# Expert layers in float32 on 32-column tiles, with each expert's output weighted and summed in memory

## The chip, the cores and the metric

The kernel runs on one core of one Trainium2 chip. The metric is the time of one execution on the device in microseconds (us). The core has five engines that run side by side and wait for each other through semaphores: TensorE (PE, matrix products; its weight loads are listed as PEld), VectorE (DVE), ScalarE (ACT), GpSimd (POOL) and SyncE (SP), which here only issues transfers (DMAs). TensorE writes its results to PSUM, eight banks of 128 partitions x 512 float32.

## The reference

The input is x, 2 x 1024 rows of 128 float32. The program computes four residual layers: attention with 16 heads of 8 (causal), a mixture of experts, attention with 16 heads of 64, and the same mixture of experts again. The change is in the mixture of experts:

```python
def _ffn(x, w1, w2, w3):
    return jax.nn.silu(x @ w1.T) * (x @ w3.T) @ w2.T
for i in range(sw1.shape[0]):            # 2 shared experts
    shared = shared + _ffn(xf, sw1[i], sw2[i], sw3[i])
logits = xf @ router_w.T + expert_bias   # 8 experts
rw, sel = jax.lax.top_k(logits, TOPK)    # TOPK = 2
rw = jax.nn.softmax(rw.astype(jnp.float32), axis=-1)
combine = jnp.einsum('tk,tke->te', rw, one_hot(sel, E))
def body(acc, ew):                       # scan over the 8 experts
    e1, e3, e2, cw = ew
    return acc + cw[:, None] * _ffn(xf, e1, e2, e3), None
out = out + shared
```

Every expert is computed for every row; `combine` is zero where a row did not choose it. The hidden size is 256, so an expert is 3 x 128 x 256 weights. x + this, on the layernorm of x, is the layer's result.

## The kernel before

`program` runs `attention_a`, `experts` ("e1"), `attention_b`, `experts` ("e2"). Each is a chain of blocks; at the end of a block all engines meet. X holds the rows (16 tiles of 128 rows). `layernorm_transposed` normalizes X and transposes it to `xh` (rounded to fp32r, a float32 form that TensorE takes in one pass) and `xl` (what the rounding left over), each 128 features x 2048 rows. Its `low` makes `xl` on DVE.

`experts` goes through ten experts (two shared, eight routed), and in each through 4 blocks of 512 rows. In its PE code:

- `up(i, w)`: half of the hidden units (128) of one block of rows, for both w1 and w3. Each product is three fp32r matmuls, `wh*xl + wl*xh + wh*xh` (lines 831 to 833), 512 columns each: six matmuls. w counts 16 such steps in a pair of experts. w1's product lands in PSUM bank w % 2, w3's in bank 2 + w % 2.
- ScalarE's `silu` (line 879) reads the first, DVE's `gate` (line 903) multiplies it with the second to G. `up` of step w + 2 waits for the gate of w, as it writes the same banks.
- ScalarE's `high` (line 883) rounds G to Gh, DVE's `low` (line 907) makes Gl = G - Gh.
- `down(i, first, n)`: the product with w2 over both halves, again three matmuls each (lines 845 to 847), into bank 4 + n % 2.
- DVE's `weigh` (line 917) multiplies it with `cw`, the routing weights of that expert spread over all 128 partitions (1.0 for the shared ones), to `tmp`; GpSimd adds `tmp` to `acc` (line 813).

So a unit of work (one block of 512 rows of one expert) is two `up` and one `down`: 18 matmuls of 512 columns, and there are 40 units in a stage. PE issues them as up, up, down, with `up` ahead. The experts run in pairs in a loop (`each_pair`: the first and the last pair written out, the others in a hardware loop).

Around that stands what follows. The weights of an expert, 384 KB, are loaded to `raw` (two buffers), and GpSimd splits them to `wh` and `wl` (lines 748, 750), about one expert ahead. The routing: PE makes the logits with 32 small matmuls (lines 855, 856), DVE picks the two largest in 19 small steps (`route`) strewn between its gates, ScalarE gives the exponential (line 894, with a table load before and one behind), PE transposes the result, DVE copies it to `cT` (line 980). SP stores `cT` to DRAM (line 791) and reads it back for each expert, spread over the partitions, with pieces of 512 bytes (line 794): `cw`, 1 MB, two buffers, so that a load waits until the expert before the last has been weighed (`tmp_ready`). At the end PE transposes `acc` (line 871), and DVE adds it to X (line 991).

Of the kernel before, what the change touches and what calls it, by code (L numbers as in the profile page):

```python
# [4 lines left out]
P = 128  # L5
B, S, E = 2, 1024, 128
N = B * S
# [58 lines left out]
def layernorm_transposed(nc, tag, X, xh, xl, ident, PS, meanwhile=None, nrm=None):  # L66
# [4 lines left out]
    with ExitStack() as c:  # L71
# [16 lines left out]
        def _(dve):  # L88
# [23 lines left out]
            for a in range(NT):  # L112
                ts(nrm[:, a, :], X[:, a, :], mean[:, a:a + 1], half[:, a:a + 1],
                   ALU.subtract, ALU.mult).then_inc(norm_ready, 1)
                if a % 4 == 3 and a > 4:
                    low(dve, a // 4 - 1)
            low(dve, 3)
# [583 lines left out]
def experts(nc, tag, X, xh, xl, PS, d, ident, cw_dram):  # L701

    WC = 3 * HID
    with ExitStack() as c:
# [7 lines left out]
        G = [sb(f"G{i}", [P, C], f32) for i in range(4)]  # L717
        Gh = [sb(f"Gh{i}", [P, C], f32r) for i in range(4)]
        Gl = [sb(f"Gl{i}", [P, C], f32r) for i in range(4)]
        tmp = [sb(f"tmp{i}", [P, C], f32) for i in range(2)]  # L720
        acc = sb("acc", [P, N], f32)
        h_ready, silu_ready, g_ready, gh_ready, gl_ready, y_ready, tmp_ready, acc_ready, w_hi, w_ready, tr, held = (
            sem(n) for n in ("h_ready", "silu_ready", "g_ready", "gh_ready", "gl_ready", "y_ready", "tmp_ready",
                             "acc_ready", "w_hi", "w_ready", "tr", "held"))
        w_ld = [sem(f"w_ld{j}") for j in range(2)]
        cw_ld = [sem(f"cw_ld{j}") for j in range(2)]
        NI = NX // 2

        rw = sb("rw", [P, NE], f32)
        rwp = sb("rwp", [P, 2 * NE], f32r)  # L730
        rwh, rwl = rwp[:, 0:NE], rwp[:, NE:2 * NE]
# [7 lines left out]
        r_ld, r_split, logits, low_logits, routed, exp_ready, cmb_tr, cT_ready, cw_st = (  # L739
            sem(n) for n in ("r_ld", "r_split", "logits", "low_logits", "routed", "exp_ready", "cmb_tr", "cT_ready", "cw_st"))  # L740
# [3 lines left out]

        def split(pool, e, i, j):
            pool.wait_ge(w_ld[j], 16 * (i + 1))
            hold(pool, held)
            nc.gpsimd.tensor_copy(wh[j][:, :], raw[j][:, :]).then_inc(w_hi, 1)  # L748
            pool.wait_ge(w_hi, e + 1)
            nc.gpsimd.tensor_tensor(wl[j][:, :], raw[j][:, :], wh[j][:, :], ALU.subtract).then_inc(w_ready, 1)  # L750

        def prepare(block):
            @block.sync
            def _(sp):
                for j in range(2):
                    sp.dma_start(raw[j][:, :], d["f_w"][j]).then_inc(w_ld[j], 16)
# [4 lines left out]
            @block.gpsimd  # L761
            def _(pool):
                split(pool, 0, 0, 0)
                pool.wait_ge(r_ld, 48)
                nc.gpsimd.tensor_copy(rwh, rw[:, :]).then_inc(r_split, 1)
                pool.wait_ge(r_split, 1)
                nc.gpsimd.tensor_tensor(rwl, rw[:, :], rwh, ALU.subtract).then_inc(r_split, 1)
                split(pool, 1, 0, 1)

        layernorm_transposed(nc, f"{tag}_ln", X, xh, xl, ident, PS, prepare)  # L770
        block = c.enter_context(nc.Block())

        def each_pair(eng, body):
            body(0, True, False)
            with eng.Fori(1, NI - 1) as i:
                body(i, False, False)
            body(NI - 1, False, True)

        @block.sync
        def _(sp):  # L780
            def body(i, first, last):
                if last:
                    return
                for j in range(2):
                    e = i * 2 + j
                    sp.wait_ge(w_ready, e + 1)
                    sp.dma_start(raw[j][:, :], d["f_w"][e + 2]).then_inc(w_ld[j], 16)
                    if first and j == 0:
                        sp.wait_ge(cT_ready, 1)

                        sp.dma_start(cw_dram.rearrange("t e p -> (t e) p"), cT[:, :]).then_inc(cw_st, 16)
                        sp.wait_ge(cw_st, 16)
                    sp.wait_ge(tmp_ready, e * 4 + 4)
                    sp.dma_start(cw[j][:, :].rearrange("p (t q) -> p t q", q=P),
                                 cw_dram[:, e, :].unsqueeze(0).broadcast_to([P, NT, P])).then_inc(cw_ld[j], 16)
            each_pair(sp, body)

        @block.gpsimd
        def _(pool):
            for j in range(2):  # L800
                nc.gpsimd.memset(cw[j][:, :], 1.0).then_inc(cw_ld[j], 16)

            def body(i, first, last):
                for j in range(2):
                    for t in range(4):
                        n = i * 8 + j * 4 + t
                        a = acc[:, t * C:(t + 1) * C]
                        pool.wait_ge(tmp_ready, n + 1)
                        if first and j == 0:
                            nc.gpsimd.tensor_copy(a, tmp[t % 2][:, :]).then_inc(acc_ready, 1)  # L810
                        else:
                            pool.wait_ge(acc_ready, n - 3)
                            nc.gpsimd.tensor_tensor(a, a, tmp[t % 2][:, :], ALU.add).then_inc(acc_ready, 1)  # L813
                    if not last:

                        split(pool, i * 2 + j + 2, i + 1, j)
            each_pair(pool, body)

        @block.tensor
        def _(pe):  # L820
            def up(i, w):

                j, t, hh = (w // 8) % 2, (w // 2) % 4, w % 2
                if w % 8 == 0:
                    pe.wait_ge(w_ready, i * 2 + w // 8 + 1)
                if not (isinstance(i, int) and i == 0 and w < 2):
                    pe.wait_ge(g_ready, i * 16 + w - 1)
                x = slice(t * C, (t + 1) * C)
# [620 lines left out]
```

## Time and profile before

| | |
|---|---|
| three timed runs | 1686.12, 1689.46, 1691.74 us, median 1689.46 |
| the profiled execution, its own time | 1689.69 us |
| its span, first to last instruction | 1687.8 us |
| mean granted clock of TensorE | 0.955 of 2.4 GHz |
| first expert stage with its layernorm | 375.9 to 583.6 us |
| second expert stage with its layernorm | 1469.7 to 1687.8 us, with the store of the result |

The profile gives the busy time of each engine over the span, the same by stretches of time, the instructions grouped by source line, and their order in time; "idle before" is the time an engine stood still ahead of an instruction, and the arrow names what it waited for. A busy matmul includes its overlap with the one behind it, so the distance from one start to the next tells what a matmul costs in a row of many. A transfer's row on SP is the issue, and the landing comes later.

### The profile page before, as it was taken

Reading aid. Unit: us, or ns where it says so; the run is one execution under the profiler, and the core shown is the slowest. Engines: PE = TensorE matmul, PEld = TensorE weight load, DVE = VectorE, ACT = ScalarE, POOL = GpSimd, SP = SyncE. Lnnn points to the kernel's source line nnn. Section 1 sums busy time; section 2 is a strip of 40 time slices with the busy share of each in tenths; the row PEclk is TensorE's granted clock in tenths of the full one; section 3 lists DMA queues with packets and bytes.
Section 4 is the critical chain, followed back from the end, with each engine's and each line's share of the span. In section 5 each row is a group of like instructions: output and inputs, shape, how many; then the busy total and the mean of one; then the engine's idle time right before and its main releaser. Section 6 shows DMA issues by size and latency. Waiting matters only on the chain. (4 is left out here: it accounts for less than half of the span.)

```text
span 1687.8 us, 26397 instructions
## 1 busy us (share of the span) xinstructions
PE 1514.8 (90%) x8338; PEld 1206.9 (72%) x8338; DVE 1360.0 (81%) x2220; ACT 982.4 (58%) x1690; POOL 522.8 (31%) x485
## 2 busy tenths in 40 slices
PE   4289999977799786999999999999999999787997
PEld 3145556546688554888888888888888888665886
DVE  6287777636798835999999999999999999766886
ACT  2045555554355344777777777777777777443553
POOL 4402211122354432233332233332233330013543
PEclk9599999997999987999999999999999999888999
DMA  3600100000344364343223343223343223003374
GB/s 108 183 1 22 36 20 20 1 20 11 61 88 89 79 238 106 76 88 83 54 50 86 76 87 80 56 51 79 83 87 77 56 54 75 20 10 70 78 84 60
DMA packets 81001, 113.82 MB, mean 67 GB/s; under 512 B 6834, under 2 KB 59058, under 8 KB 80819
## 3 DMA queue, kind: packets, MB, share of 16 engines
q1 hardware_dynamic: 80082, 109.98, 29.1%
q10 hardware_dynamic: 864, 3.15, 0.6%
q8 instruction: 31, 0.51, 0.1%
q14 instruction: 24, 0.19, 0.0%
HBM read 46.86 MB, written 15.86 MB: 37 GB/s over the span
## 5 line engine op out<-in xcount | busy, mean ns | idle before, releaser
L242 ACT ACTIVATE ab_PTh<-PS 128x512 fp32r<-128x512 f32 x512 | 278.7, 596 | 213.5 <-PE PS L196 213.5
L248 DVE TENSOR_TENSOR ab_PTl<-PS,ab_PTh 128x512 fp32r<-128x512 f32 x512 | 329.4, 685 | 30.1 <-ACT ab_PTh L242 19.6
L222 DVE TENSOR_REDUCE ab_nmax<-PS 128x1 f32<-128x1024 f32 x256 | 311.0, 1215 | 30.7 <-PE PS L184 30.7
L228 ACT ACTIVATE ab_probs<-PS,ab_nmax 128x1024 f32<-128x1024 f32 x256 | 286.7, 1120 | 2.6 <-DVE ab_nmax L222 2.6
L196 PE MATMUL PS<-ident,ab_probs 128*128 128x128 f32 x2048 | 266.5, 273 | 0.1
L196 PEld LDWEIGHTS PS<-ident,ab_probs 128*128 128x128 f32 x2048 | 237.6, 141 | 27.9 <-issue 1.1
L182 PE MATMUL PS<-ab_K,ab_QS 128*128 128x512 f32 x512 | 224.0, 438 | 13.3 <-PEq L1130 12.4
L659 DVE TENSOR_REDUCE pa_NMP<-PS 128x4 f32<-128x512 f32 x288 | 176.4, 683 | 64.9 <-PE PS L539 64.2
L184 PE MATMUL PS<-ab_K,ab_QS 128*128 128x512 f32 x512 | 202.3, 395 | 0.0
L213 PE MATMUL PS<-ab_PTl,ab_V 128*128 128x512 f32 x512 | 201.9, 394 | 0.0
L213 PE MATMUL PS<-ab_PTh,ab_V 128*128 128x512 f32 x512 | 200.5, 392 | 0.8 <-ACT ab_OT L258 0.8
L1097 POOL TENSOR_TENSOR ab_T<-ab_T 128x1024 f32<-128x1024 f32 x32 | 78.8, 2464 | 391.3 <-DVE ab_T L1085 391.3
L630 ACT ACTIVATE ca_PT<-PS 128x1024 f32<-128x1024 f32 (+1 forms) x192 | 149.0, 810 | 83.4 <-PE PS L570 81.7
L879 ACT ACTIVATE e_sl<-PS 128x512 f32<-128x512 f32 x160 | 95.8, 598 | 161.2 <-PE PS L833 161.2
L903 DVE TENSOR_TENSOR e_G<-e_sl,PS 128x512 f32<-128x512 f32 x160 | 109.1, 682 | 54.9 <-ACT e_sl L879 53.9
L831 PE MATMUL PS<-xl,e_wh 128*128 128x512 f32 x320 | 130.9, 409 | 24.9 <-DVE e_G L903 19.1
L907 DVE TENSOR_TENSOR e_Gl<-e_G,e_Gh 128x512 fp32r<-128x512 f32 x160 | 144.7, 904 | 0.2
L813 POOL TENSOR_TENSOR e_acc<-e_acc,e_tmp 128x512 f32<-128x512 f32 x72 | 94.4, 1312 | 138.0 <-DVE e_tmp L917 135.6
L643 POOL TENSOR_SCALAR_AFFINE_SELECT ca_PT<-ca_PT 128x256 f32<-128x256 f32 x128 | 52.0, 407 | 256.8 <-ACT ca_PT L630 254.3
L832 PE MATMUL PS<-xh,e_wl 128*128 128x512 f32 x320 | 128.2, 401 | 0.0
L833 PE MATMUL PS<-xh,e_wh 128*128 128x512 f32 x320 | 128.0, 400 | 0.0
L182 PEld LDWEIGHTS PS<-ab_K,ab_QS 128*128 128x128 f32 x512 | 97.7, 191 | 25.0 <-issue 12.8
(188 smaller groups left out, 2668.8 us busy)
## 6 DMA issues: line engine op xcount, KB each, us to landing
e_cw<-cw SPq DMA_DIRECT2D x16, 1024.0 KB, 16.2
ab_K<-ab_rh SPq DMA_DIRECT2D x64, 256.0 KB, 5.0
ab_K<-ab_T SPq DMA_DIRECT2D x64, 256.0 KB, 5.1
ab_QS<-ab_rh SPq DMA_DIRECT2D x32, 256.0 KB, 3.0
ab_QS<-ab_T SPq DMA_DIRECT2D x32, 256.0 KB, 3.7
ab_VS<-v_b SPq DMA_DIRECT2D x16, 512.0 KB, 4.2
e_raw<-in_f_w SPq DMA_DIRECT2D x20, 384.0 KB, 16.2
v_b<-ab_probs SPq DMA_DIRECT2D x8, 512.0 KB, 2.6
```

Of the source, the lines that this page charges most:

```text
L182: ins = nc.tensor.matmul(out, q, K1[j][:, h * C:h * C + n], start=True, stop=causal and not last)
L184: ins = nc.tensor.matmul(out, q, K2[j][:, h * C:h * C + n], start=False, stop=True)
L196: ins = nc.tensor.transpose(PS[:, TB[m % PL0], (kt - a) * P:(kt - a + 1) * P], prob[k % 2][:, kt * P:(kt + 1) * P], ident[:, :])
L213: ins = nc.tensor.matmul(PS[0:vm, 6, q0:C], V[j][:, kt, :], part[:, kt, q0:C], start=kt == 0 and part is PTh[g], stop=kt == nk - 1 and par ...
L222: nc.vector.tensor_reduce(nmax[:, k % 4:k % 4 + 1], src, AX.X, ALU.max, negate=True).then_inc(A.max_ready, 1)
L228: nc.scalar.activation(prob[k % 2][:, 0:w], flat(bank(k))[:, 0:w], ACT.Exp, bias=nmax[:, k % 4:k % 4 + 1], scale=1.0, **kw).then_inc(A.p_r ...
L242: nc.scalar.activation(part(k, PTh, a, b), src(m, a, b), ACT.Copy).then_inc(A.ph_ready, 1)
L248: nc.vector.tensor_tensor(part(k, PTl, a, b), src(m, a, b), part(k, PTh, a, b), ALU.subtract).then_inc(A.pl_ready, 1)
L630: nc.scalar.activation(PT[t % NPB][:, :, off:C], PS[:, bk:bk + 2, off:C], ACT.Exp).then_inc(p_ready, 1)
L659: nc.vector.tensor_reduce(NMP[G % 2][:, :, qt, kt:kt + 1], o4, AX.X, ALU.max, negate=True).then_inc(m_free, 1)
L831: nc.tensor.matmul(PS[:, bk, :], wh[j][:, cs], xl[:, x], start=True, stop=False)
L907: nc.vector.tensor_tensor(Gl[w % 4][:, :], G[w % 4][:, :], Gh[w % 4][:, :], ALU.subtract).then_inc(gl_ready, 1)
```

## The change

In both expert stages:

- No splitting. The layernorm's result is kept once, in float32 (`xn`), and `low` in the layernorm is not done there. Weights stay in float32 and are used as loaded. ScalarE's `high`, DVE's `low` and GpSimd's `split` are gone.
- Each product of 128 x 128 weights is four matmuls with 32 columns of weights each, into the PSUM partitions 0, 32, 64 and 96 on, 512 columns moving, float32. Six groups of four stand where the 18 matmuls of a unit stood. The 16 logits matmuls are float32 too.
- All ten experts' weights have a place of their own (W, 30 KB a partition) and are loaded in the layernorm's block; so has each routed expert's `cw` (64 KB a partition). The eight loads of `cw` are issued one behind the other as soon as `cT` is stored.
- DVE's `take` copies the first shared expert's output to Y, adds the second's (from PSUM), and multiplies the routed ones' with `cw` to `tmp` (four buffers); GpSimd adds `tmp` to Y for the routed experts alone. G has eight buffers. PE is four `up` steps ahead of `down` in place of three.
- The final transposes and the addition to X go by quarters, each as soon as its quarter of Y is ready. The loops are written out.

```diff
-        raw = [sb(f"raw{j}", [P, WC], f32) for j in range(2)]
-        wh = [sb(f"wh{j}", [P, WC], f32r) for j in range(2)]
-        wl = [sb(f"wl{j}", [P, WC], f32r) for j in range(2)]
-        cw = [sb(f"cw{j}", [P, N], f32) for j in range(2)]
+        xn = sb("xn", [P, N], f32)
+        W = sb("W", [P, NX, WC], f32)
+        cw = sb("cw", [P, NE, N], f32)
...
         @block.sync
         def _(sp):
+            sp.wait_ge(cT_ready, 1)
+            sp.dma_start(cw_dram.rearrange("t e p -> (t e) p"), cT[:, :]).then_inc(cw_st, 16)
+            sp.wait_ge(cw_st, 16)
+            for i in range(NE):
+                sp.dma_start(cw[:, i, :].rearrange("p (t q) -> p t q", q=P),
+                             cw_dram[:, i, :].unsqueeze(0).broadcast_to([P, NT, P])).then_inc(cw_ld[i], 16)
...
                 for bk, col in ((hh, hh * P), (2 + hh, HID + hh * P)):
-                    cs = slice(col, col + P)
-                    nc.tensor.matmul(PS[:, bk, :], wh[j][:, cs], xl[:, x], start=True, stop=False)
-                    nc.tensor.matmul(PS[:, bk, :], wl[j][:, cs], xh[:, x], start=False, stop=False)
-                    ins = nc.tensor.matmul(PS[:, bk, :], wh[j][:, cs], xh[:, x], start=False, stop=True)
+                    for q in range(0, P, GR):
+                        ins = nc.tensor.matmul(PS[q:q + GR, bk, :], W[:, x, col + q:col + q + GR],
+                                               xn[:, t * C:(t + 1) * C], start=True, stop=True)
                 ins.then_inc(h_ready, 1)
...
+            for w in range(2, AHEAD):
+                up(w)
+            for n in range(NQ):
+                for w in (2 * n + AHEAD, 2 * n + AHEAD + 1):
+                    if w < NW:
+                        up(w)
+                down(n)
+            for t in range(4):
+                pe.wait_ge(y_out, NQ - 4 * SH - 3 + t)
+                for a in range(4):
+                    col = t * C + a * P
+                    ins = nc.tensor.transpose(PS[:, t, a * P:(a + 1) * P], Y[:, col:col + P], ident[:, :])
+                ins.then_inc(tr, 1)
...
+            def take(n):
+                x, t = n // 4, n % 4
+                y, o = Y[:, t * C:(t + 1) * C], PS[:, 4 + n % 2, :]
+                dve.wait_ge(y_done, n + 1)
+                if x == 0:
+                    ins = nc.vector.tensor_copy(y, o)
+                elif x < SH:
+                    dve.wait_ge(y_taken, n - 3)
+                    ins = tt(y, y, o, ALU.add)
+                else:
+                    if t == 0:
+                        dve.wait_ge(cw_ld[x - SH], 16)
+                    if n >= 4 * SH + 4:
+                        dve.wait_ge(y_out, n - 4 * SH - 3)
+                    ins = tt(tmp[n % 4][:, :], o, cw[:, x - SH, t * C:(t + 1) * C], ALU.mult)
+                ins.then_inc(y_taken, 1)
+
+            for w in range(NW):
+                gate(w)
+                if w >= 5 and w % 2 == 1:
+                    take((w - 5) // 2)
```

GR is 32, NX 10, NE 8, SH 2, C 512, P 128, NW 80, NQ 40, AHEAD 4.

On the SP queue before, in the first expert stage (`e_raw`: an expert's weights, `cw`: the routing weights in DRAM, `e_cw`: their copy on 128 partitions; the rows from line 787 on alternate further, in the loop):

```order
L756 DMA e_raw<-in_f_w 128x768 x2
L757 DMA e_rw<-in_router 128x8
L758 DMA e_bias<-in_ebias 128x8
L759 DMA e_rank<-in_rank 128x8
L787 DMA e_raw<-in_f_w 128x768 [waits e1_w_ready]
L791 DMA cw<-e_cT 128x128 [waits e1_cT_ready]
L794 DMA e_cw<-cw 128x16x128 [waits e1_tmp_ready,e1_cw_st]
L787 DMA e_raw<-in_f_w 128x768 [waits e1_w_ready]
L794 DMA e_cw<-cw 128x16x128 [waits e1_tmp_ready]
```

And in the changed kernel, `e_W` being the weights of all experts:

```order
L741 DMA e_W<-in_f_w 128x768
L742 DMA e_rw<-in_router 128x8
L743 DMA e_bias<-in_ebias 128x8
L744 DMA e_rank<-in_rank 128x8
L746 DMA e_W<-in_f_w 128x768 x9
L754 DMA cw<-e_cT 128x128 [waits e1_cT_ready]
L757 DMA e_cw<-cw 128x16x128 [waits e1_cw_st]
L757 DMA e_cw<-cw 128x16x128 x7
```

The loads of weights have moved ahead of the block, and the loads of `e_cw` follow each other with no wait but that for the store.

On DVE before, around the copy of `cT` in the first expert stage (`e_G`: the gated half, `e_Gl`: its low part, `e_tmp`: the weighed output):

```order
L903 TENSOR_TENSOR e_G<-e_sl,PS 128x512 [waits e1_silu_ready]
L907 TENSOR_TENSOR e_Gl<-e_G,e_Gh 128x512 [waits e1_gh_ready]
L917 TENSOR_TENSOR e_tmp<-PS,e_cw 128x512 [waits e1_acc_ready,e1_y_ready]
L903 TENSOR_TENSOR e_G<-e_sl,PS 128x512 [waits e1_silu_ready]
L907 TENSOR_TENSOR e_Gl<-e_G,e_Gh 128x512 [waits e1_gh_ready]
L903 TENSOR_TENSOR e_G<-e_sl,PS 128x512 [waits e1_silu_ready]
L907 TENSOR_TENSOR e_Gl<-e_G,e_Gh 128x512 [waits e1_gh_ready]
L980 COPY e_cT<-PS 128x128 [waits e1_cmb_tr]
L917 TENSOR_TENSOR e_tmp<-PS,e_cw 128x512 [waits e1_acc_ready,e1_y_ready]
```

And in the changed kernel, from the copy of `cT` to the second routed expert's first take (in the stretch left out, takes and gates alternate):

```order
L844 TENSOR_TENSOR e_G<-e_sl,PS 128x512 [waits e1_y_done,e1_silu_ready]
L918 COPY e_cT<-PS 128x128 [waits e1_cmb_tr]
L844 TENSOR_TENSOR e_G<-e_sl,PS 128x512 [waits e1_y_done,e1_silu_ready]
L897 TENSOR_TENSOR e_Y<-e_Y,PS 128x512 [waits e1_y_taken,e1_y_done]
L844 TENSOR_TENSOR e_G<-e_sl,PS 128x512 [waits e1_y_done,e1_silu_ready] x2
...
L844 TENSOR_TENSOR e_G<-e_sl,PS 128x512 [waits e1_y_done,e1_silu_ready] x2
L903 TENSOR_TENSOR e_tmp<-PS,e_cw 128x512 [waits e1_cw_ld0,e1_y_done]
L844 TENSOR_TENSOR e_G<-e_sl,PS 128x512 [waits e1_y_done,e1_silu_ready] x2
L903 TENSOR_TENSOR e_tmp<-PS,e_cw 128x512 [waits e1_y_done]
...
L903 TENSOR_TENSOR e_tmp<-PS,e_cw 128x512 [waits e1_y_out,e1_cw_ld1,e1_y_done]
L844 TENSOR_TENSOR e_G<-e_sl,PS 128x512 [waits e1_y_done,e1_silu_ready] x2
```

The low parts are gone, and the take that waits for `cw_ld0` stands in DVE's queue with two gates behind it; the same returns every fourth take with the next load. PE's `up` steps wait for those gates.

## Rows read from the trace of the kernel before

**Rows 1.** Page, part 1: busy us of each engine, share, instructions.
```profile
PE 1514.8 (90%) x8338; PEld 1206.9 (72%) x8338; DVE 1360.0 (81%) x2220; ACT 982.4 (58%) x1690; POOL 522.8 (31%) x485
```

**Rows 2.** Windows by stage; per engine busy us (count); last clock, DMA share, GB/s.
```profile
375.90:393.20 17.30, 4.75 (x16) 2.92 (x16) 15.60 (x49) 3.89 (x6) 5.58 (x6) 0.54 0.14 47
393.20:583.60 190.40, 175.54 (x769) 142.34 (x769) 151.51 (x225) 93.91 (x164) 78.82 (x58) 0.97 0.31 61
1487.10:1682.10 195.00, 179.16 (x769) 145.39 (x769) 148.15 (x225) 93.74 (x164) 78.46 (x58) 0.94 0.40 60
480.00:485.00 5.00, 5.00 (x24) 4.14 (x23) 4.32 (x8) 3.03 (x6) 2.35 (x2) 1.00 0.47 112
445.00:450.00 5.00, 2.32 (x11) 1.58 (x9) 0.00 (x0) 1.35 (x3) 0.00 (x0) 1.00 0.64 77
450.00:455.00 5.00, 0.00 (x0) 0.00 (x0) 0.64 (x2) 0.00 (x0) 0.00 (x0) 0.74 0.86 172
455.00:460.00 5.00, 4.30 (x11) 3.14 (x12) 5.00 (x7) 1.75 (x3) 4.62 (x3) 0.58 0.66 88
```

**Rows 3.** Timeline, PE, one unit: start us, us, what.
```profile
461.69 0.39 PE L831 MATMUL PS<-xl,e_wh 128*128 128x512 f32 x1
...
465.77 0.39 PE L831 MATMUL PS<-xl,e_wh 128*128 128x512 f32 x1
```

**Rows 4.** Timeline, SP queue, first expert stage.
```profile
436.50 0.34 SPq L791 DMA_DIRECT2D cw<-e_cT  x1
438.05 0.38 SPq L794 DMA_DIRECT2D e_cw<-cw  x1
```

**Rows 5.** Timeline, DVE, end of the stall.
```profile
454.36 0.69 DVE L917 TENSOR_TENSOR e_tmp<-PS,e_cw 128x512 f32<-128x512 f32 x1 [10.45 <-DMA e_cw<-cw]
```

**Rows 6.** Groups, 393 to 584 us: busy us, mean ns | idle before, releaser.
```profile
L907 DVE TENSOR_TENSOR e_Gl<-e_G,e_Gh 128x512 fp32r<-128x512 f32 x80 | 74.5, 932 | 0.1
L903 DVE TENSOR_TENSOR e_G<-e_sl,PS 128x512 f32<-128x512 f32 x80 | 54.5, 681 | 23.4 <-ACT e_sl L879 23.0
L879 ACT ACTIVATE e_sl<-PS 128x512 f32<-128x512 f32 x80 | 47.9, 598 | 78.3 <-PE PS L833 78.3
L813 POOL TENSOR_TENSOR e_acc<-e_acc,e_tmp 128x512 f32<-128x512 f32 x36 | 47.5, 1320 | 69.2 <-DVE e_tmp L917 66.8 <-DMA e_raw<-in_f_w 2.4
```

**Rows 7.** Timeline, PE, a burst of L589; last row: its group, 332.5 to 336.2.
```profile
332.58 3.64 PE L589 MATMUL PS<-ca_PT,pa_Va 128*32 128x512 f32 x32
336.15 0.61 PE L570 MATMUL PS<-ca_QX,pa_KZ 128*128 128x384 f32 x2
...
L589 PE MATMUL PS<-ca_PT,pa_Va 128*32 128x512 f32 x32 | 3.6, 595 | 0.0
```

**Rows 8.** Windows of load traffic; last row: tile e_cw, landing times.
```profile
439.00:452.00 13.00, 8.32 (x37) 6.57 (x35) 4.52 (x7) 3.95 (x7) 1.29 (x1) 1.00 0.56 74
549.60:564.00 14.40, 14.40 (x65) 11.73 (x64) 13.90 (x18) 8.52 (x16) 7.62 (x6) 1.00 0.47 71
1647.00:1662.00 15.00, 15.00 (x67) 12.40 (x67) 12.93 (x19) 8.72 (x16) 8.31 (x6) 1.00 0.84 74
438.00:467.00 29.00, 20.62 (x84) 16.27 (x83) 16.78 (x24) 10.00 (x18) 9.51 (x7) 0.88 0.57 100
454.00:455.00 1.00, 0.00 (x0) 0.00 (x0) 0.64 (x2) 0.00 (x0) 0.00 (x0) 0.50 0.99 326
...
DMA to landing us min/median/max: 15.1/16.2/23.3
```

**Rows 9.** Timeline, all engines, start of the first stage; ScalarE in the second.
```profile
392.25 0.69 DVE L85 TENSOR_TENSOR xl<-PS,xh 128x512 fp32r<-128x512 f32 x1 [0.60 <-ACT xh L125]
393.24 0.77 PE L831 MATMUL PS<-xl,e_wh 128*128 128x512 f32 x1 [1.66 <-PEq L71]
...
1513.11 1.28 ACT L894 ACT_TABLE_LOAD   x1
```

**Rows 10.** Timeline, end of the first stage.
```profile
580.39 1.73 PEld L871 LDWEIGHTS PS<-ident,e_acc 128*128 128x128 f32 x16 [2.55 <-POOL e_acc L813]
```

More of the change, by code:

```diff
@@ L114, in _ @@
                    ALU.subtract, ALU.mult).then_inc(norm_ready, 1)
-                if a % 4 == 3 and a > 4:
+                if xl is not None and a % 4 == 3 and a > 4:
                     low(dve, a // 4 - 1)
-            low(dve, 3)
+            if xl is not None:
+                low(dve, 3)
         @block.scalar
@@ L743, in experts @@
         DIF, CMB = 12, 18
[L745 to L750, printed above, removed]
+        TURN = 14
         def prepare(block):
@@ L759, in _ @@
                 sp.dma_start(rank[:, :], d["rank"].broadcast_to([P, NE])).then_inc(r_ld, 16)
[L761 to L770, printed above, removed]
@@ L771, in experts @@
-        block = c.enter_context(nc.Block())
[L773 to L777, printed above, removed]
+                for i in range(1, NX):
+                    sp.dma_start(W[:, i, :], d["f_w"][i]).then_inc(w_ld[i], 16)
+        layernorm_transposed(nc, f"{tag}_ln", X, xn, None, ident, PS, prepare)
+        block = c.enter_context(nc.Block())
         @block.sync
@@ L780, in _ @@
         def _(sp):
[L781 to L795, printed above, removed]
@@ L803, in body @@
[L803 to L816, printed above, removed]
@@ L824, in up @@
                 if w % 8 == 0:
[L825 to L828, printed above, removed]
+                    pe.wait_ge(w_ld[x], 16)
+                if w >= 2:
+                    pe.wait_ge(g_ready, w - 1)
+                if w == TURN:
+                    pe.wait_ge(routed, CMB + 1)
+                    nc.tensor.transpose(PS[:, hh, 0:P], flat(cmb), ident[:, :]).then_inc(cmb_tr, 1)
+                    pe.wait_ge(cT_ready, 1)
@@ L850, in _, with down @@
-            for w in range(3):
-                up(0, w)
+            def down(n):
+                x, t = n // 4, n % 4
+                pe.wait_ge(g_ready, 2 * n + 2)
+                if n == 0:
+                    pe.wait_ge(routed, 1)
+                if n >= 2:
+                    pe.wait_ge(y_taken, n - 1)
+                for hh in range(2):
+                    src = G[(2 * n + hh) % GBUF]
+                    for q in range(0, P, GR):
+                        col = 2 * HID + hh * P + q
+                        ins = nc.tensor.matmul(PS[q:q + GR, 4 + n % 2, :], W[:, x, col:col + GR], src[:, :],
+                                               start=hh == 0, stop=hh == 1)
+                ins.then_inc(y_done, 1)
@@ L857, in _ @@
             ins.then_inc(logits, 1)
-            def body(i, first, last):
-                for n in range(8):
-                    if first and n == 6:
-                        pe.wait_ge(routed, CMB + 1)
-                        nc.tensor.transpose(PS[:, 7, 0:P], flat(cmb), ident[:, :]).then_inc(cmb_tr, 1)
-                    for w in (2 * n + 3, 2 * n + 4):
-                        if not last or w < 16:
-                            up(i, w)
-                    down(i, first, n)
-            each_pair(pe, body)
@@ L879, in silu @@
                 nc.scalar.activation(sl[w % 4][:, :], PS[:, w % 2, :], ACT.Silu).then_inc(silu_ready, 1)
-            def high(i, w):
-                act.wait_ge(g_ready, i * 16 + w + 1)
-                nc.scalar.activation(Gh[w % 4][:, :], G[w % 4][:, :], ACT.Copy).then_inc(gh_ready, 1)
-            silu(0, 0)
-            def body(i, first, last):
-                for w in range(16):
-                    if not last or w < 15:
-                        silu(i, w + 1)
-                    high(i, w)
-                    if first and w == 8:
-                        act.wait_ge(routed, DIF + 1)
-                        nc.scalar.activation(e, dif, ACT.Exp).then_inc(exp_ready, 1)
@@ L994, in attention_b @@
+            for n in range(NQ - 2, NQ):
+                take(n)
+            for t in range(4):
+                dve.wait_ge(tr, t + 1)
+                x = flat(X[:, 4 * t:4 * t + 4, :])
+                nc.vector.tensor_tensor(x, x, PS[:, t, :], ALU.add)
 def attention_b(nc, X, xh, xl, ident, PS, d):
```

147 lines of the change are left out of this document (53 added, 94 removed).

## The prediction

> **What bounds the kernel now.** I read the page first, then busy time by stage, then one stage's groups, its order in time, and its transfers.
> TensorE (PE) is busy 90% of the span [rows 1]. The change touches two stages: 393.2 to 583.6 us and 1487.1 to 1682.1 us, 190.4 and 195.0 us long; the layernorms ahead of them take 17.3 us each [rows 2]. Everything else keeps its instructions.
> Inside an expert stage PE has no gap in steady state (5.00 of 5 us from 480 to 485) [rows 2]. One unit of work is two "up" steps and one "down" step, 18 matmuls of 512 columns; it runs from 461.69 to 465.77, 4.08 us, so 0.227 us a matmul [rows 3]. 40 units make 163 us. The rest of the 190 is the start and one stall: from 447 to about 456 PE does nothing, because VectorE (DVE) waits 10.45 us for the first load of routing weights, issued at 438.05 and used at 454.36 [rows 2, 4, 5]. DVE's and ScalarE's groups are shorter than PE's [rows 6]. So PE sets the pace, and a transfer once takes its place.
>
> **PE work.** Three fp32r matmuls on 128 columns become one float32 product, cut into four 32-column matmuls. The kernel has that form already: L589, weights 128x32, moving 128x512, float32. 32 of them start at 332.58, and the next line starts at 336.15: 3.57 us for 8 groups of four, 0.446 us each; the burst without its last overlap, (3.64 - 0.60)/7, gives 0.434 [rows 7]. I take 0.434. A unit has six groups, hence 2.60 us instead of 4.08.
> The chain that lets "up" step w+2 start after w: two groups start at 0 and 0.43, the last ends 0.60 later (1.03), then silu 0.60 and the gate 0.68 with some 0.03 between them, about 2.40 us [rows 6, 7]. That is below 2.60, so PE alone would still be the bound, by 0.2.
> DVE: the `Gl` subtraction goes, 74.5 us a stage; left are two gates and one take of 0.68 in a unit, 2.0 of 2.60 [rows 6]. ScalarE loses its copies and keeps 1.2 a unit. GpSimd keeps one 1.32 addition a unit and loses the weight splits; Y goes to it instead of `acc` [rows 6]. None is the bound.
>
> **The transfers.** This is the step on which the sum rests. Before, the SP queue issues a load of routing weights (1 MB, in 512-byte pieces) only when its buffer is free. Now all eight are queued at once behind the store of `cT`, as the SP rows of the order show, and expert k of the eight cannot be added before load k is there. PE offers an expert each 4 x 2.60 = 10.4 us. What does a load cost? Alone, 15.1 us at the least from issue to landing, 16.2 in the median [rows 8]. While only such loads were moving, the core moved 71 to 74 GB/s: 1.049 MB / 74 = 14.2 us, and that also in 439 to 452, where a second one was queued behind the first [rows 8]. Two loads together with two weight loads (0.79 MB, which move at some 300 GB/s, 2.6 us, by the 326 of 454 to 455) took the 29.0 us from 438 to 467: (29.0 - 2.6)/2 = 13.2 [rows 8]. I take 13.5 for each of a queue of eight, as a full queue hides the start of each. That is above 10.4, so the stage becomes bound by its loads, 3.1 us an expert.
>
> **When the queue starts.** Before, `cT` is stored 43.3 us after the stage's start (436.50 - 393.2) [rows 4]. Now 14 up and 5 down steps stand before the transpose of the weights: 19 x 0.87 = 16.5 us. To that come 16 small routing matmuls (2 to 3 us), the clock at its lower level in the first 4 to 5 us, which also stretched the first matmul to 0.77 us [rows 9], and DVE's 19 short routing steps at about 0.3 and two table loads of 1.28 us on ScalarE, during which gates wait [rows 9]. Walking these through DVE's new order gives 27 us; 22 is PE alone with nothing waiting, 35 the old time shortened by the matmuls only. The first load is issued 1.55 us behind the store, as from 436.50 to 438.05 [rows 4]: 28.6.
>
> **The sum for a stage.** 28.6 + 1.5 (first data and last receipt, the time the 64 KB store took) + 8 x 13.5 = 138.1 us: the last load is there. What is late then: DVE takes (36), gates 78 and 79, takes 37 to 39, PE two down steps between them, GpSimd four additions of 1.32 one after another (0.7 + 4 x 1.3 = 6.0), then the transposes and X of the last quarter, about 2.0: 8.3 with the barrier. Before, all 16 transposes waited for the last addition, and the tail from 580.39 on was 3.2 us [rows 10]. New stage 146.4. Saved: 190.4 - 146.4 = 44.0 and 195.0 - 146.4 - 1.0 (its tail ran at the lower clock) = 47.6.
> Layernorm: the last `low` on DVE, 0.69 us from 392.25 and just ahead of the stage's start, goes [rows 9]: 0.7 twice, 1.4. The ten weight loads are issued there at 0.4 us each, 4 us inside a stage of 17.3 in which SP is free; expert k's are wanted only 10.4 k us later. The first matmul no longer waits for a split: within the start above. The memset of `cw` goes, hidden.
> Sum: 44.0 + 47.6 + 1.4 = 93.0. 1687.8 - 93.0 = 1594.8 us of span, and with the 1.9 us by which the profiled execution's own 1689.69 exceeds its span, 1596.7. The median of the runs before, 1689.46, is that execution's time within 0.3 us: I forecast **1597 us**.
> Own range: 0.7 us a load is 11 us over both stages, 5 us of start in each is 10: together some 19 either way, 1578 to 1616.
>
> **Rival A: the loads are not the limit.** If eight queued loads stream faster than 10.4 us each, PE sets the pace after a short stall: the first load at 37 us, then 32 units x 2.60 = 83, tail 5: 125 a stage. Saved 65.4 + 69.0 + 1.4 = 135.8, so 1554 us. For it: the share of the DMA engines was only 0.47 to 0.56 in two of the three load windows, though with the same GB/s as at 0.84 [rows 8]. Against it: the rate did not rise with a second load queued. In the Trainium skill, "DMA: Bandwidth & Descriptors" (Specifications, Bandwidth) gives line rate from 512 bytes on, and 1 MB in 6.15 us; by that this rival would be the case. The trace disagrees, with 15.1 us for its fastest such load [rows 8].
>
> **Rival B: each load costs its full lone time.** If nothing overlaps between loads, 8 x 16.2 = 129.6 us behind 28.6, tail 8.3: 166.5. Saved 23.9 + 27.5 + 1.4 = 52.8: 1637 us. For it: the single median of 16.2. Against: two loads plus weights in 29.0.
>
> **Rival C, slower: the 32-column matmuls do not run side by side at this length.** Place: PE, each group; price 0.86 us instead of 0.43, as if only two of the four overlapped. It decides from the point where a unit costs more than 13.5 / 4 = 3.4 us. A unit would be 5.2 us, a stage 40 x 5.2 + 11 = 219: 28.6 and 24 us longer, 1.4 back: 1741 us. Against it: L589's 3.57 us for 32, and in these bursts the weights and shapes are of the same form [rows 7]. Different is only that bursts there are 3.6 us long, here 100.
> "FP8 and Floating Point Precision" of the Trainium skill says that true FP32 takes four passes through the array. With 0.227 us for one pass of 512 columns a group would cost 0.9, and this rival would hold; the row has 0.43 to 0.45, so the trace disagrees.
> The clock belongs here too: it fell in the 9 us stall and its mean was still 0.58 in the 5 us behind it [rows 2]. With waits of 3 us an expert it may fall again, but what that costs PE (a few us at half speed) is covered by the same 3 us of waiting for the load, unless it stays low throughout.
>
> **How the numbers follow.** Forecast 0.69, A 0.12, B 0.13, C 0.05, and 0.01 for savings that cancel. A difference of 0.3%, 5 us, is about what a measurement of this kernel can tell. Forecast, A and B are all faster: 0.94; within 0.3% 0.01; slower 0.05. The range reaches from 1562 (a load price just at PE's 10.4: first load at 41 us, 83 of units and 5 of tail, 129 a stage, 61 + 65 + 1.4 saved) to 1637 (B), and leaves out most of A and all of C.
>
> **What the profile after would show.** Groups of four 32-column matmuls 0.43 us apart; the store of `cT` 22 to 35 us into each stage; DVE's take waiting for `e_cw` some 3 us at each of the eight experts, after a first wait of about 10; the core at 74 to 80 GB/s without a pause for 108 us; stages of about 146 us. Wrong would be: no waits for `e_cw` after the first (A), waits of 6 us (B), groups 0.86 apart (C), or PE waiting for gates (`e_G`) while the loads are ahead, which would say that the 2.40 us chain is mis-sized.

## The result: slower, and the profile after

The changed kernel takes 1726.59 us in the median of four runs (1722.01 to 1727.32) against 1688.15 us of four runs of the kernel before: 1.022 times, with a 95% interval of 1.0193 to 1.0246. I had forecast 1597 us with a range of 1562 to 1637. The time lies 90 us above the top of the range, and the sign is wrong as well.

The profiled execution has a span of 1725.6 us, 37.8 more than before. The page's busy times of the engines, which answer to [rows 1]:

```profile
PE 1589.8 (92%) x10738; PEld 1103.6 (64%) x10738; DVE 1227.5 (71%) x2050; ACT 898.5 (52%) x1530; POOL 436.3 (25%) x421
```

The same stretches as in [rows 2], layernorm block and expert stage, first pair and second pair (stretch, length, then busy time and count of PE, PEld, DVE, ACT, POOL; granted clock, DMA share, GB/s):

```profile
376.80:388.10 11.30, 4.18 (x16) 2.83 (x16) 9.39 (x45) 3.88 (x7) 0.00 (x0) 0.70 0.81 258
388.10:602.80 214.70, 212.59 (x1969) 67.67 (x1969) 89.64 (x144) 51.82 (x84) 40.78 (x32) 1.00 0.22 46
1488.20:1499.70 11.50, 4.33 (x18) 2.95 (x19) 9.39 (x45) 3.94 (x7) 0.00 (x0) 0.50 0.76 259
1499.70:1719.90 220.20, 216.85 (x1969) 115.45 (x1969) 89.76 (x144) 51.80 (x84) 40.91 (x32) 0.99 0.23 44
```

The expert stages grew by 24 and 25 us. (The second is the longer one in both kernels. In the changed one the mean granted clock was 1.00 in the first 5 us of the first stage, and 0.71 in those of the second.) TensorE is busy for 212.6 of 214.7 us in the first: there is no wait left to speak of, it simply has more to do. The two layernorm blocks ahead of them, 17.3 and 17.4 us before, became 6 us shorter each, which no step of mine had. That is the whole balance: +24.1 - 6.0 + 25.2 - 5.9, and +0.9 and -0.5 from the parts of the program that did not change, makes 37.8. (These are taken from the first row of a block to the first row of the next one; the windows above and in [rows 2] end up to 0.3 us ahead of that.)

Where the time in a stage goes is seen in its groups. Columns: line, engine, operation, tiles, shapes, count; busy us, mean ns of one; idle time before, and what ended it.

```profile
L784 PE MATMUL PS<-e_xn,e_W 128*32 128x512 f32 x1280 | 144.5, 592 | 1.3 <-PEq L71 0.9 <-DVE e_cT L918 0.4
L800 PE MATMUL PS<-e_G,e_W 128*32 128x512 f32 x640 | 75.6, 592 | 0.0
L844 DVE TENSOR_TENSOR e_G<-e_sl,PS 128x512 f32<-128x512 f32 x80 | 55.0, 688 | 104.2 <-ACT e_sl L831 104.1
L831 ACT ACTIVATE e_sl<-PS 128x512 f32<-128x512 f32 x80 | 47.8, 597 | 154.5 <-PE PS L784 154.5
L903 DVE TENSOR_TENSOR e_tmp<-PS,e_cw 128x512 f32<-128x512 f32 x32 | 22.1, 691 | 14.1 <-PE PS L800 14.1
```

The counts of the first two rows are the key. The code issues 80 up steps of two groups of four matmuls, 640, and 40 down steps of eight, 320. The trace has 1280 and 640 rows. A float32 matmul leaves two rows in this profile. One set of four rows of TensorE, and the rows of weight loads behind it, show it in time (start us, us, engine, line, what, count, idle before):

```profile
479.94 0.61 PE L784 MATMUL PS<-e_xn,e_W 128*32 128x512 f32 x4
480.37 0.13 PEld L800 LDWEIGHTS PS<-e_G,e_W 128*32 128x32 f32 x4 [0.30 <-issue]
480.80 0.13 PEld L800 LDWEIGHTS PS<-e_G,e_W 128*32 128x32 f32 x4 [0.30 <-issue]
481.23 0.13 PEld L800 LDWEIGHTS PS<-e_G,e_W 128*32 128x32 f32 x4 [0.30 <-issue]
481.65 0.13 PEld L784 LDWEIGHTS PS<-e_xn,e_W 128*32 128x32 f32 x4 [0.30 <-issue]
```

Four rows of 0.59 us each fit into 0.61 us, so their starts lie within 0.02 us. The rows do not name their tile; but the rows of matmuls of full width, in the first experiment below, come singly, 0.43 us apart, so I take four that start together for the four tiles, side by side. And there are four rows every 0.43 us: that is the 0.434 I had read out of [rows 7], but it is half a group of four matmuls. A group costs 0.86 us, a unit of six groups 5.16 instead of the 4.08 of its 18 fp32r matmuls [rows 3], and 40 units in two stages 86 us more.

The remaining forecasts of the stage, against this trace. The store of the transposed routing weights and the loads behind it:

```profile
425.38 0.33 SPq L754 DMA_DIRECT2D cw<-e_cT  x1
426.93 60.75 SPq L757 DMA_DIRECT2D e_cw<-cw  x8
```

The store comes 37 us after the stage's start instead of 27. What the core moved while the eight loads were under way, by windows:

```profile
427.00:440.00 13.00, 13.00 (x124) 3.90 (x120) 4.81 (x7) 3.57 (x6) 0.00 (x0) 1.00 0.35 72
440.00:450.00 10.00, 10.00 (x100) 3.09 (x96) 4.13 (x6) 2.09 (x5) 1.27 (x1) 1.00 0.71 128
...
490.00:500.00 10.00, 10.00 (x96) 2.99 (x92) 3.96 (x6) 2.29 (x4) 2.55 (x2) 1.00 0.52 114
500.00:510.00 10.00, 10.00 (x100) 3.01 (x95) 4.13 (x6) 2.09 (x5) 2.42 (x2) 1.00 0.07 18
```

And the time from issue to landing of a load of tile e_cw, which answers to the last line of [rows 8]:

```profile
DMA to landing us min/median/max: 14.9/24.9/30.2
```

The eight loads, 8.4 MB, were over by about 501, 74 us after the first was issued: 9.2 us each, not 13.5. An expert now costs TensorE 4 x 5.16 = 20.6 us, so no VectorE take of the stage waited for a load (the 14.1 us of L903 above are all waits for TensorE).

### The profile page after: what moved, and what is told of

It reads as the page before. It is cut to its first block and busy times, and to the rows that moved or that the text cites. A ratio compares the mean times of both kernels' runs of the same rounds, so it can differ in the third digit from the quotient of the medians.

```text
span 1725.6 us, 30497 instructions
## 1 busy us (share of the span) xinstructions
PE 1589.8 (92%) x10738; PEld 1103.6 (64%) x10738; DVE 1227.5 (71%) x2050; ACT 898.5 (52%) x1530; POOL 436.3 (25%) x421
## 5 line engine op out<-in xcount | busy, mean ns | idle before, releaser
L784 PE MATMUL PS<-e_xn,e_W 128*32 128x512 f32 x2560 | 313.5, 598 | 4.2 <-PEq L71 1.9
L784 PEld LDWEIGHTS PS<-e_xn,e_W 128*32 128x32 f32 x2560 | 114.8, 111 | 166.0 <-issue 161.6
L767 POOL TENSOR_TENSOR e_Y<-e_Y,e_tmp 128x512 f32<-128x512 f32 x64 | 81.7, 1276 | 422.7 <-DVE e_tmp L903 422.7
L800 PE MATMUL PS<-e_G,e_W 128*32 128x512 f32 x1280 | 172.1, 592 | 0.0
L540 PE MATMUL PS<-pa_KZ,pa_QB 128*128 128x512 f32 x288 | 114.0, 436 | 1.8
L183 PEld LDWEIGHTS PS<-ab_K,ab_QS 128*128 128x128 f32 x512 | 97.6, 191 | 25.2 <-issue 12.9
```

The costliest lines, as they stand in the source:

```text
L183: ins = nc.tensor.matmul(out, q, K1[j][:, h * C:h * C + n], start=True, stop=causal and not last)
L784: ins = nc.tensor.matmul(PS[q:q + GR, bk, :], W[:, x, col + q:col + q + GR], xn[:, t * C:(t + 1) * C], start=True, stop=True)
L800: ins = nc.tensor.matmul(PS[q:q + GR, 4 + n % 2, :], W[:, x, col:col + GR], src[:, :], start=hh == 0, stop=hh == 1)
```

## The experiments

Four kernels asked about the matmul price, three about what had been missed or was left in the kernel before. Each was timed beside the kernel before on the same chip.

**full_width: is it the cut into four tiles?** The changed kernel with one float32 matmul of 128 columns in place of each four of 32.

```diff
-for q in range(0, P, GR):
-    ins = nc.tensor.matmul(PS[q:q + GR, bk, :], W[:, x, col + q:col + q + GR], ...)
+ins = nc.tensor.matmul(PS[:, bk, :], W[:, x, col:col + P], ...)
```

> The changed kernel, but each product is one float32 matmul with all 128 weight columns instead of four with 32. Theory (a float32 matmul is run as two matmuls, each of which takes 0.43 us for 512 columns, and the four tiles only share the array that the full one fills): 3840 / 4 = 960 matmuls in the two stages appear as 1920 rows, a product costs 0.86 us again, a unit 5.16, and the whole time stays at 1727 us within 0.5%. Rival (the splitting into tiles is what doubles the cost, and a float32 product in full width costs 2 x 0.227): a unit of about 2.7 us, stages near 125 us, 1550 us in all.

Measured: 1723.49 us, 1.0206 times before (1.0183 to 1.023), span 1723.7. The lines of its up and down steps (count; duration in ns, least, median, most):

```profile
L783 PE MATMUL PS<-e_xn,e_W x640: 592/592/1201, 388.8 to 1708.8; 128*128 128x512 f32 x160
L798 PE MATMUL PS<-e_G,e_W x320: 592/592/593, 402.8 to 1713.9; 128*128 128x512 f32 x160
```

(The counts by shape at the end of such rows cover a part of the rows only.) A piece of its weight loads in time:

```profile
480.80 0.19 PEld L798 LDWEIGHTS PS<-e_G,e_W 128*128 128x128 f32 x1 [0.24 <-issue]
481.23 0.19 PEld L798 LDWEIGHTS PS<-e_G,e_W 128*128 128x128 f32 x1 [0.24 <-issue]
```

Over both stages its code has 320 and 160 such matmuls, the trace 640 and 320 rows, one every 0.43 us. So one full matmul of 512 columns costs the same 0.86 us as four 32-column ones, and the tiling gives and takes nothing here. Side by side, as the starts of their rows say above, the four tiles together cost what the full width costs.

**tile_order: do neighbouring tiles need each other?** The changed kernel with the two loops of an up step exchanged, so that each 32-column tile is used twice in a row instead of every fourth time.

```diff
-for bk, col in (...):
-    for q in range(0, P, GR):
+for q in range(0, P, GR):
+    for bk, col in (...):
```

> The changed kernel, the same 32-column matmuls, but in the up steps each tile is used twice in a row (first for w1, then for w3) before the next tile. Theory (the four tiles are streams of their own, side by side, each with two matmuls of 0.43 us for a product): if a tile's stream may run ahead of the others, an up step stays at 1.72 us and the time at 1727. Rival (matmuls start strictly in the order of the program): an up step has to wait for its own tile at every second matmul and takes up to 5 x 0.86 = 4.3 us, so a unit 10.3 us and the time some 400 us more.

Measured: 1727.57 us in one run, span 1725.9: no change. The order within these eight matmuls made no difference. The rows of the trace do not tell which tile each belongs to, so why it makes none stays open.

**fp32r_thrice: what does the rest of the change bring?** The changed kernel with every product as three fp32r matmuls of 128 columns, as many as before (the same operands each time, so that the numbers are three times too large; the weights are rounded once by GpSimd at the start of the stage).

```diff
+for r in range(3):
+    ins = nc.tensor.matmul(PS[:, bk, :], Wr[:, x, col:col + P],
+                           xn[:, t * C:(t + 1) * C], start=r == 0, stop=r == 2)
```

> The same, but each product's fp32r matmul is issued three times, which gives PE the 18 matmuls of 512 columns of a unit that the kernel before had (the output is three times too large in each product, for the time alone). All else of the change stays: no splitting of activations, the weights loaded ahead, the queue of eight loads, the output by quarters. Theory (the float32 tiles cost 5.16 - 4.08 = 1.08 us a unit, and the rest of the change gains): unit 4.08, stages of about 174 us, 1640 us, a ratio of 0.97. Rival (the rest gains nothing, the 38 us come from elsewhere): 1688 us.

Measured: 1640.2 us, 0.9719 times before (0.9696 to 0.9742). The change falls apart into two sides. Everything but the matmuls' type gains about 48 us against the kernel before: its first layernorm block takes 11.5 us and its first stage 175.1, against 17.3 and 190.6. The type costs 86 us on top, 1726.6 - 1640.2, which is the 80 units at 1.08 us. This kernel makes no low parts, so the 48 us are no gain that a kernel of the full precision could have as they stand.

**fp32r_once: the forecast's regime.** The same with a single fp32r matmul per product, so that the low parts are left out; TensorE then costs 6 x 0.227 = 1.36 us a unit, and what comes behind it shows.

```diff
-for r in range(3):
-    ... start=r == 0, stop=r == 2)
+for r in range(1):
+    ... start=r == 0, stop=r == 0)
```

> The changed kernel with every product as a single fp32r matmul of 128 columns (the low parts are left out, so the output has the precision of fp32r alone; GpSimd rounds the weights to fp32r at the start of the stage). It makes PE fast (6 x 0.227 = 1.4 us a unit) so that the queue of eight loads can be seen as a limit. Recorded price of 13.5 us a load: DVE waits for e_cw at every expert, the last load lands near 24 + 3 + 108, stages of about 140 us, 1570 us in all. Rival (the loads go at 9.2 us each, as the 8.4 MB in about 74 us of the changed kernel's trace say): stages of about 105 to 110 us, 1500 us. Third (neither; DVE's three passes of 0.6 us a unit set the pace): 90 to 95 us, 1475 us.

Measured: 1521.4 us in one run, span 1519.7. This is by far the fastest of all, at a lower precision of the products. A window in the middle of its first stage, and the stage from TensorE's first matmul on (the block starts 1.0 us earlier, at 385.85, and TensorE waits for the first rounded weights):

```profile
480.00:485.00 5.00, 3.91 (x14) 1.94 (x12) 4.49 (x8) 2.88 (x5) 3.27 (x3) 1.00 0.62 108
386.90:500.50 113.60, 84.58 (x273) 49.83 (x273) 83.96 (x145) 50.07 (x85) 47.72 (x42) 0.87 0.37 78
```

Its store, its loads and takes of VectorE, in time (start us, us, what):

```profile
412.35 0.33 SPq L758 DMA_DIRECT2D cw<-e_cT  x1
413.88 62.55 SPq L761 DMA_DIRECT2D e_cw<-cw  x8
...
429.36 0.69 DVE L911 TENSOR_TENSOR e_tmp<-PS,e_cw 128x512 f32<-128x512 f32 x1 [7.57 <-DMA e_cw<-cw]
474.98 0.69 DVE L911 TENSOR_TENSOR e_tmp<-PS,e_cw 128x512 f32<-128x512 f32 x1 [0.82 <-DMA e_cw<-cw]
483.27 0.68 DVE L911 TENSOR_TENSOR e_tmp<-PS,e_cw 128x512 f32<-128x512 f32 x1
484.21 1.29 DVE L852 TENSOR_TENSOR e_G<-e_sl,PS 128x512 fp32r<-128x512 f32 x2 [0.25 <-ACT e_sl L839]
485.42 0.68 DVE L911 TENSOR_TENSOR e_tmp<-PS,e_cw 128x512 f32<-128x512 f32 x1
492.44 0.69 DVE L911 TENSOR_TENSOR e_tmp<-PS,e_cw 128x512 f32<-128x512 f32 x1 [0.45 <-DMA e_cw<-cw]
```

The takes lie 2.15 us apart (483.27 to 485.42): VectorE, busy 4.49 of 5 us with two gates and one take, now all but sets the pace; for the rest it waits 0.25 us a unit for a silu. Four units make 8.6 us an expert. The loads just keep up with that: after the 7.6 us for the first one, two takes of this stage wait 0.8 and 0.5 us. The last of these waits ends at 492.4, 78.6 us after the first load was issued, so the eight loads cost 9.8 us each here, and not 13.5. The 1521 us lie between the 1500 of the expected rate of 9.2 and the 1570 of my recorded one, and the stage of 114.6 us above the 105 to 110 of the former. With a unit of 2.60 us, above these 2.15, and loads of at most 9.8 us, below 10.4, TensorE would have set the pace: by these runs a group at my price would have made it rival A and not my forecast. That is an estimate; no run had such a unit.

**pool_in_ln: why did the layernorm block shrink?** The changed kernel, and GpSimd again makes the old split of two experts' weights beside the layernorm (the results are used by nothing).

```diff
+for e in range(2):
+    pool.wait_ge(w_ld[e], 16)
+    nc.gpsimd.tensor_copy(spare[:, 0, :], W[:, e, :]).then_inc(spent, 1)
+    pool.wait_ge(spent, 2 * e + 1)
+    nc.gpsimd.tensor_tensor(spare[:, 1, :], W[:, e, :], spare[:, 0, :], ALU.subtract).then_inc(spent, 1)
```

> The changed kernel, and in each layernorm block GpSimd also does what it did there before: for the weights of two experts one cast and one subtraction of 128x768 (the results are used by nothing). The computation is the changed kernel's. In question is why the block before the expert stage shrank from 17.3 to 11.3 us. Theory (GpSimd's work slows VectorE's small operations beside it): the block is back at about 17 us in both stages, its 128x16 TENSOR_SCALARs of VectorE at about 1.9 us instead of 0.17 to 0.18, and the whole is 12 us slower than the changed kernel, about 1738 us. Rival (the block is shorter because the weights' loads are issued in another order and no subtraction for the split's low part is left in it): it stays at 11.3 us, the whole at 1727 us.

Measured: 1734.53 us, 1.0256 times before (1.0228 to 1.0284). By the ratios that is 6 us above the changed kernel, by the medians 7.9 and by the spans 8.6; the intervals of the two ratios overlap, so the blocks themselves must decide it. They are 15.7 and 15.2 us long instead of 11.3 and 11.5. The rows of GpSimd and VectorE in the first of them:

```profile
380.84 0.87 POOL L746 CAST e_spare<-e_W 128x768 fp32r<-128x768 f32 x1 [11.89 <-DMA e_W<-in_f_w]
381.79 1.80 POOL L748 TENSOR_TENSOR e_spare<-e_W,e_spare 128x768 fp32r<-128x768 f32 x1
385.03 0.82 POOL L746 CAST e_spare<-e_W 128x768 fp32r<-128x768 f32 x1 [1.44 <-DMA e_W<-in_f_w]
...
380.93 0.81 DVE L97 TENSOR_TENSOR e_ln_st<-e_ln_bn 128x16 f32<-128x16 f32 x1
381.88 1.74 DVE L100 TENSOR_TENSOR e_ln_st<-e_ln_st 128x16 f32<-128x16 f32 x1
385.18 0.70 DVE L110 TENSOR_SCALAR e_ln_st<-e_ln_st 128x16 f32<-128x16 f32 x1
```

An operation of 128x16 that takes 0.17 us elsewhere lasts until the operation of GpSimd that was already running is over: the one at 381.88 ends at 383.62, GpSimd's subtraction at 383.59; the one at 380.93 ends at 381.74, GpSimd's cast at 381.71; the one at 385.18 ends at 385.88, the next cast at 385.85. It is not slowed, it is held back. The Trainium skill says the same in "SBUF — State Buffer" (Who interferes with whom): VectorE and GpSimd share a pair of ports that one of them has for a whole instruction, and the other waits. These rows agree to within 0.03 us. Each VectorE operation held back is on the path, as they depend on each other. In this run it lengthened the two blocks by 4.4 and 3.7 us. I had expected the whole 6, and 1.9 us for each TENSOR_SCALAR of 128x16; but only those were held that came up while an instruction of GpSimd ran, and most stayed at 0.17.

How the 6 us of the real difference divide can be read from the trace of the kernel before. In its first block:

```profile
379.79 1.81 POOL L750 TENSOR_TENSOR e_wl<-e_raw,e_wh 128x768 fp32r<-128x768 f32 x1
379.97 1.67 DVE L100 TENSOR_TENSOR e_ln_st<-e_ln_st 128x16 f32<-128x16 f32 x1
...
385.40 2.14 DVE L113 TENSOR_SCALAR e_ln_nrm<-X,e_ln_st 128x128 f32<-128x128 f32 x8
```

Four operations of 128x16 were held there, at 0.54, 1.67, 0.82 and 1.31 us instead of 0.17 to 0.19: 3.6 us. From the first normalisation (L113, 385.40) to the end of the block it took 7.8 us, in the changed kernel 5.5 (382.62 to 388.10). No instruction of GpSimd ran in that part; what stood in it before and is gone now are VectorE's four subtractions of 0.69 us for the low parts. So 3.6 us are GpSimd's and 2.3 the low parts'. In the second block it is 3.7 and 2.2.

**early_routing: the stall of the kernel before.** The kernel before with its order moved: routing matmuls after two up steps, three routing steps behind each gate, the copy of the transposed weights four steps earlier, the last transposes by quarters.

```diff
-if first and 1 <= w <= 7:
-    for s in range(2 * w - 2, min(2 * w, DIF + 1)):
+if first and 1 <= w <= 5:
+    for s in range(3 * w - 3, min(3 * w, DIF + 1)):
...
-if first and w == 15:
+if first and w == 11:
```

> The kernel before with its order moved and nothing else: routing matmuls after two up steps instead of three, three routing steps of VectorE behind each gate instead of two, the weights' transpose and the store of cT some four units earlier, and the transposes of acc start by quarters as the additions end. All work and all rounding stay. Theory (of the prediction, which held in its view of the kernel before: the stall at the first routing weights and the tail are what PE loses in a stage): the store comes 6 to 9 us earlier after the stage's start, VectorE's first wait for e_cw falls from 10.45 to at most 2 us, and each stage is 8 to 10 us shorter, about 1669 to 1672 us in all. Rival (the routing chain is set by ScalarE and VectorE, not by where its steps stand): the store comes at the same time, no change, 1688 us.

Measured: 1668.05 us, 0.9878 times before (0.9857 to 0.9899). Its first stage as a window:

```profile
391.30:573.10 181.80, 176.10 (x769) 143.70 (x769) 148.99 (x226) 93.93 (x165) 78.47 (x59) 0.97 0.32 64
```

And in time the store of cT, and the take that waited 10.45 us before [rows 5]:

```profile
427.46 0.34 SPq L791 DMA_DIRECT2D cw<-e_cT  x1
...
444.92 0.69 DVE L919 TENSOR_TENSOR e_tmp<-PS,e_cw 128x512 f32<-128x512 f32 x1 [1.23 <-DMA e_cw<-cw]
```

The store comes 36.2 us after the stage's start instead of 43.3 [rows 4], the wait falls to 1.2 us, and the stage from 190.6 to 181.8. The whole gains 21.4 us, and 1668 lies just below the 1669 to 1672 expected. So 21 of the 48 us that the change gains beside its matmuls were to be had by order alone.

**early_and_ln: faster than both.** In addition, the first expert's split is made by ScalarE and VectorE in the layernorm block, and the second expert's by GpSimd after it, so that GpSimd does nothing beside VectorE's small operations.

```diff
-split(pool, 0, 0, 0)
+nc.scalar.activation(wh[0][:, :], raw[0][:, :], ACT.Copy).then_inc(w_hi, 1)
...
+nc.vector.tensor_tensor(wl[0][:, :], raw[0][:, :], wh[0][:, :], ALU.subtract).then_inc(w_ready, 1)
```

> As early_routing, and GpSimd no longer works in the layernorm block: the first expert's split there is made by ScalarE (high part) and VectorE (low part), the second expert's by GpSimd at the start of the expert stage. All work and all rounding stay those of the kernel before. Theory (contention of GpSimd with VectorE's small operations): the layernorm block goes from 17.3 to about 12 to 13 us (11.3 of the changed kernel and some 1 us of the added split on VectorE), so 1658 to 1661 us, faster than both kernels. Rival (the block's length has another cause): it stays at 17 us or grows by the added split, 1669 to 1672 us; or the second expert's weights come late and PE waits for them by 2 us or more in each stage.

Measured: 1662.93 us, 0.9838 times before (0.9815 to 0.9861). It keeps all work and all rounding of the kernel before. The block ahead of the first stage as a window:

```profile
375.20:390.80 15.60, 4.76 (x16) 2.91 (x16) 12.90 (x51) 4.94 (x8) 0.00 (x0) 0.54 0.16 51
```

What was added to VectorE's chain in it:

```profile
379.49 0.95 DVE L773 TENSOR_TENSOR e_wl<-e_raw,e_wh 128x768 fp32r<-128x768 f32 x1
380.33 1.28 ACT L126 ACT_TABLE_LOAD   x1
381.87 0.25 DVE L109 RECIPROCAL e_ln_st<-e_ln_st 128x16 f32<-128x16 f32 x1 [1.35 <-ACT e_ln_st L126]
```

The block takes 15.6 us instead of the 17.5 of early_routing, not the 12 to 13 I expected; the second one takes 16.7 instead of 17.9. What I had left out: the added subtraction costs 0.95 us in VectorE's chain; ScalarE's table load for the square root now stands behind its copies, and VectorE waits 1.35 us for it; and the subtractions for the low parts stay: from the first normalisation at 383.00 to the end at 390.80 it is again 7.8 us, though GpSimd does nothing in this block. The gain over early_routing is 5.1 us in the medians, of which the two blocks show 3.0. Against the kernel before it is 26.5 us.

## Why the prediction was wrong, step by step

**What bounds the kernel.** Right: TensorE sets the pace in a stage, and the one stall is the first load of routing weights. early_routing took most of that stall away and gained what it had been worth.

**"PE work": the step that failed.** "3.57 us for 8 groups of four" took each row of L589 for a matmul. The line's group over the whole program before was there to be read:

```profile
L589 PE MATMUL PS<-ca_PT,pa_Va x768: 272/540/617, 113.9 to 369.8; 128*32 128x512 f32 x96, 128*32 128x384 f32 x32, 128*32 128x256 f32 x32, 128*32 128x128 f32 x32
```

768 rows, while its loops issue 96 bursts of four, 384 matmuls. So the 32 rows of [rows 7] are 16 matmuls in 4 groups, and the same 3.57 us give 0.89 us a group, or 0.87 without the burst's last overlap. The mechanism was right, four narrow matmuls side by side cost as much as one; the term was mis-sized by a factor of two: 5.16 us a unit, not 2.60. Against the 4.08 of [rows 3], 118 us of TensorE time saved over both stages (80 x 1.48) became 86 us lost (80 x 1.08).

I had the means to see it. Page and trace count the rows of a line, the code gives its matmuls. And I had a rule that spoke against me: "FP8 and Floating Point Precision" (TensorE Precision Notes) of the Trainium skill has a true FP32 product take four passes, and I wrote that the trace disagreed. It agrees within 5%: four times the 0.227 us of one fp32r matmul is 0.91, the runs show 0.86. When a rule and a row differ by a plain factor of two, the row's count has to be proved before the rule is put aside. This was rival C, at 0.86 us a group and 1741 us, to which I gave 0.05. Its price was right. Its reason was not, as four rows start together and not two, and full_width pays the same with no tiles at all. Its point of decision was not right either: 3.4 us came from loads of 13.5 us, and with the measured 9.2 it is 2.3. Its 1741 us is 14 too high; 10.5 of these are the layernorm's gain, of which it had 1.4 of 11.9.

**"The transfers", on which the sum was to rest: wrong too, and without effect on this time.** The forecast was 13.5 us a load in a full queue; the trace has 9.2, and fp32r_once 9.8. I had drawn the price from stretches with one or two loads queued [rows 8], and the first 13 us of the full queue do move only 72 GB/s; after that it is 114 to 132. Why the rate rises then, none of these runs tells. (The text also adds 11 and 10 us to 19 for its own range; it is 21, and nothing hangs on it.)

**"When the queue starts".** Forecast 27 us, bounds 22 and 35; measured 37.3 and 40.5, above the bound. The 19 steps ahead of the transpose cost TensorE twice what I took. In fp32r_once, at 1.36 us of TensorE a unit, the store comes 26.5 us after the block's start, in fp32r_thrice 33.6.

**The gates' chain.** I let an up step follow after 2.40 us. With TensorE out of the way fp32r_once runs a unit in 2.15: 1.9 of VectorE (two gates and a take, forecast 2.0) and 0.25 of waiting for a silu. That does not test the 2.40 us, as fp32r matmuls shorten this chain too. In the changed kernel TensorE needs 5.16 a unit, and its trace shows no wait of TensorE for a gate.

**ScalarE, VectorE, GpSimd bound nothing.** Right: ScalarE idled 154.5 us of a stage for TensorE, VectorE 104.1 for ScalarE behind it.

**Layernorm: a gain missed.** I forecast 0.7 us in each block, the last low part, and it was 6. The low parts were worth 2.3, as the other three stand in VectorE's chain too. GpSimd's split I put at nothing in this block, without a reason; it held VectorE's chain back by 3.6 us there. In [rows 2] the block's 17.3 us, with 5.58 of GpSimd in them, were there to be asked about.

**The tail and start of a stage.** By the unit's +1.08 us alone the first stage should have grown by 43.2, and it grew by 24.1. Of the 19 us between, 10.0 are TensorE's waits for gates in the stage before, 8.4 of them for the one that stood behind the take of [rows 5] in VectorE's queue. For the rest the faster start (the mean granted clock of the stage's first 5 us is 1.00 now and was 0.52) and the tail by quarters offer themselves. No run separates these.

## What to carry to other kernels

- Before a burst of rows is divided into a price, set the count of rows beside the count of instructions in the code. Here each float32 matmul stood as two rows, each float32 transpose and each fp32r matmul as one: the 1969 rows of the first stage after are 2 x (960 + 16) matmuls and 17 transposes.
- Three fp32r matmuls (0.68 us for 512 columns) are cheaper on TensorE than one float32 (0.86), however it is tiled; the split paid here, as its work lay beside TensorE's. Keep it off GpSimd where VectorE has a chain of small operations: it cost that chain 3.6 us in a block of 17.3.
- Where the main term of a change is uncertain, look at what else it does. Here the new arithmetic was the loss, 86 us, and all that came with it the gain, 48 us; early_and_ln has 26 of these without the new arithmetic.

## What the runs showed of the hardware

- A float32 matmul moving 512 columns costs TensorE 0.86 us at the full clock, as one of 128 columns or as four of 32 side by side; an fp32r one 0.227.
- VectorE operations of 0.17 us, with two SBUF tensors or one as input, lasted 0.54 to 1.74 us, to the end of the GpSimd operation that was running.
- Loads of 1 MB that copy 512-byte pieces to all partitions took 15 to 16 us alone, and 9.2 us each in a queue of eight, with 72 GB/s in the first 13 us and 114 to 132 behind them (9.8 us each in fp32r_once).
- The unchanged part of the program ahead of the first stage ended between 373.7 and 377.6 us in the nine traces, a scatter of nearly 4 us that has nothing to do with the edits; differences of this size between two spans are to be read by stage.
